# Weight casts, z buffers, causal masks and last rows rearranged in an attention and expert kernel

**Trace summary.** One profiled execution on the slowest core, in us unless ns is written; L12 is line 12 of the kernel. 1 busy time (PEld: TensorE's weight loads), 2 busy tenths in 40 slices (PEclk: granted clock), 3 DMA queues, 4 the chain that ended last, 5 costly groups with the idle time before them and its releaser, 6 DMA issues.

```text
span 1128.2 us, 20632 instructions; the slowest of 8 cores (1123.6 to 1128.2 us)
## 1 busy us (share of the span) xinstructions
PE 919.8 (82%) x5697; PEld 352.7 (31%) x5784; DVE 683.0 (61%) x1043; ACT 667.1 (59%) x814; POOL 435.4 (39%) x399
## 2 busy tenths in 40 slices
PE   0818989989999887533898999999999778888865
PEld 0404444445445422110232333233333222222222
DVE  2439898899895566421663655345344655866673
ACT  2334646465455277532765676666667878886761
POOL 3225556555466686101121222111221515522465
PEclk9959999999999979765899999999999989999998
DMA  9982735536666899999756565655553999986871
GB/s 188 226 213 85 196 105 163 141 126 155 155 173 149 195 140 159 143 136 161 131 161 183 184 205 188 208 183 167 176 206 138 251 310 307 254 195 167 153 129 75
DMA packets 99881, 196.81 MB, mean 174 GB/s; under 512 B 14888, under 2 KB 50856, under 8 KB 99584
## 3 DMA queue, kind: packets, MB, share of 16 engines
q0 software_dynamic: 31120, 84.23, 35.5%
q1 hardware_dynamic: 68512, 111.00, 34.7%
q10 hardware_dynamic: 144, 0.26, 0.1%
HBM read 163.21 MB, written 63.77 MB: 201 GB/s over the span
## 4 chain that ended last, share of the span: by engine, by line
PE 59%; DMA 12%; SPq 8%; issue 7%; ACT 5%; DVE 5%; POOL 2%; DVEq 0%; ACTq 0%; POOLq 0%
PE ps L992 13%; PE ps L807 12%; PE ps L853 10%; PE ps L920 9%; PE ps L939 8%; DMA slots<-s_tokid,s_idx 4%; DMA s_we<-yslots,s_idx 4%; PE ps L955 4%; ACT s_sb L1177 3%; SPq L587 3%; PE ps L977 2%; DMA xnrows<-s_sb 2%; SPq L676 1%; DMA yslots<-s_early 1%; PE ps L785 1%
## 5 line engine op out<-in xcount | busy, mean ns | idle before, releaser
L1177 ACT ACTIVATE s_sb<-ps 128x1024 bf16<-128x1024 f32 (+2 forms) x454 | 401.7, 932 | 141.6 <-PE ps L920 138.1
L920 PE MATMUL ps<-s_sb 64*128 64x512 bf16 (+3 forms) x1232 | 195.1, 367 | 57.4 <-ACT s_sb L1177 24.4
L939 PE MATMUL ps<-s_sb 128*64 128x512 bf16 (+3 forms) x1232 | 182.5, 378 | 54.0 <-ACT s_sb L1199 47.5
L807 PE MATMUL ps<-s_we 128*128 128x512 bf16 x747 | 172.9, 383 | 3.6 <-ACT s_we L1128 1.2
L992 PE MATMUL ps<-s_we,s_sb 128*128 x588 | 161.1, 384 | 6.3 <-issue 4.2
L1527 DVE CAST s_sb<-ps 128x1024 bf16<-128x1024 f32 x73 | 89.3, 1224 | 117.2 <-PE ps L920 116.1
L1529 DVE TENSOR_TENSOR s_sb<-s_sb 128x1024 bf16<-128x1024 bf16 (+3 forms) x186 | 122.5, 658 | 19.7 <-DVE s_sb L1519 0.5
L853 PE MATMUL ps<-s_we 128*128 128x512 bf16 x496 | 116.8, 390 | 2.1 <-DVE s_we L1327 0.8
L920 PEld LDWEIGHTS ps<-s_sb 64*128 64x128 bf16 x1232 | 54.1, 94 | 199.0 <-issue 193.9
L1756 POOL TENSOR_TENSOR s_sb<-s_we 128x512 bf16<-128x512 f32 x64 | 80.4, 1277 | 91.9 <-DVE s_we L1327 91.7
L1327 DVE SCALAR_TENSOR_TENSOR s_we<-ps,s_bkT,s_we 128x512 f32<-128x512 f32 x128 | 88.7, 744 | 33.2 <-ACT s_sb L1148 32.7
(11 more groups left out here) (132 smaller groups left out, 961.1 us busy)
## 6 DMA issues: line engine op xcount, KB each, us to landing
s_we<-x SPq DMA_DIRECT2D x44, 512.0 KB, 9.7
s_we<-we POOLq DMA_DIRECT2D x16, 1024.0 KB, 33.1
s_sb<-kvsp SPq DMA_DIRECT2D x8, 2048.0 KB, 16.2
s_sb<-kvsp SPq DMA_DIRECT2D x8, 1536.0 KB, 11.5
yslots<-s_sb POOLq DMA_DIRECT2D x20, 512.0 KB, 4.0
yslots<-s_early POOLq DMA_DIRECT2D x19, 512.0 KB, 4.2
s_we<-rope SPq DMA_DIRECT2D x8, 1024.0 KB, 11.1
kvsp<-s_sb SPq DMA_DIRECT2D x32, 256.0 KB, 7.5
```

What stands on the lines that cost most here:

```text
L807: mm = E.matmul(ptri[n % 3][:, eo * 512:(eo + 1) * 512], w[c // 4][:, c % 4 * D + ki * 128: c % 4 * D + ki * 128 + 128], xnT[g % 2][:, ki ...
L920: mm = E.matmul(bank(slot[i][0] + u)[:, off:512], kv[load_of[n]][64 * u:64 * u + 64, at:at + 128], qT[n % 4][64 * u:64 * u + 64, off:512], ...
L939: mm = E.matmul(pz[64 * u:64 * u + 64, off:512], kv[load_of[n]][:, at + u * 64:at + u * 64 + 64], pat[i % NPAT][:, u * 512 + off:(u + 1) * ...
L1177: E.activation(both_heads(pat[i % NPAT], off), pair(i, off), AF.Square).then_inc(s_act, 1)
```

**Starting point.**

- time, median of 3 runs: 1128.09 us (lowest 1126.77)
- profiled execution: 1129.71 us, span of its slowest core 1128.2 us
- spans of the cores: 1123.6 to 1128.2 us, granted clock 0.926 to 0.941
- TensorE busy: 919.8 us, 82%
- VectorE, ScalarE, GpSimd busy: 61%, 59%, 39%
- 60 to 420 us (projections): TensorE 315.32 of 360 us, granted clock 0.93, DMA share 0.62
- 420 to 460 us (first steps): TensorE 26.36 of 40 us, granted clock 0.88, DMA share 0.99
- 460 to 540 us: TensorE 36.82 of 80 us, granted clock 0.66, DMA share 1.00
- 540 to 700 us: TensorE 148.53 of 160 us, granted clock 0.97, DMA share 0.61
- 1090 to 1128 us: TensorE 20.61 of 38 us, granted clock 0.82

**Computes.**

```python
xn = _layernorm(x)                                  # x: (4, 4096, 1024)
q, k, v = split(xn @ Wq.T + bq), split(xn @ Wk.T + bk), split(xn @ Wv.T + bv)
q = _apply_rope(_rmsnorm(q, norm_w), cos, sin)      # 16 heads of 64
k = _apply_rope(_rmsnorm(k, norm_w), cos, sin)
scores = jnp.einsum('bqhd,bkhd->bhqk', q, k)
pattern = jnp.square(scores / D_HEAD) * causal
z = jnp.einsum('bhqk,bkhd->bqhd', pattern, v).reshape(B, S, D_MODEL)
s = xn + z @ Wo.T
logits = xn @ gate_w.T + gate_b                     # top 2 of 8 experts
gate_score = softmax(where(keep > 0, logits, -inf))
g = silu(sum_e gate_score_e * (xn @ expert_w_e + expert_b_e))
out = x + s * g
```

**Change tried.**

- Casts of weight blocks 8 and 9 move one group of tokens ahead in the projections, and those of blocks 10, 11, 12 and 6 come into the projections too. The nine that are left are issued every eighth group from group 2 (13, every sixth group, before).
- The first twelve units use six z buffers, four of them in the tensor `early`; then two, as before. The semaphores of the gathered rows go from 12 to 6, and so rows 6 to 11 are gathered between the output rows and not all at once.
- GpSimd's masks (`"P"`) are gone. Instead a diagonal block may be squared by ScalarE and then masked by VectorE (`"M"`).
- Expert work starts at group 96, the load of the slot table at group 72 (44 before), the first gathers at 80 (60 before), the output projection at 238.
- The first seven head pairs' products of rows 12 to 14 are issued between the last three groups instead of behind them, and ScalarE's row 14 in group 320.

```diff
-CH_FROM, CH_TO = 88, 206
-O_FROM, O_TO = 240, 316
+CH_FROM, CH_TO = 96, 206
+O_FROM, O_TO = 238, 316
...
-                        act += 1.02
+                        act += 2.2
...
-                    masked = max(pool, by_a + 0.1) + 0.8
-                    if mask and i < 2 * CH_FROM and masked < by_v + 0.4:
-                        who.append("P")
-                        act, pool = by_a, masked
-                        freed["S", i], ready[i] = by_a + 0.1, masked + 0.1
+                    late = max(dve, by_a + 0.1) + 0.35
+                    if mask and late < by_v:
+                        who.append("M")
+                        act, dve = by_a, dve + 0.35
+                        freed["S", i], ready[i] = by_a + 0.1, late + 0.5
...
+    ZEARLY = 12
...
+    last_xn_at[NB] = [RCO - 2]
...
-        zst = [sb2[:, 26656 + 512 * i:27168 + 512 * i] for i in range(2)]
+        zst = ([sb2[:, 26656 + 512 * i:27168 + 512 * i] for i in range(2)]
+               + [early[:, 512 * i:512 * i + 512] for i in range(4)])
...
+        def z_buf(n):
+            if n < ZEARLY:
+                return n % 6, n // 6
+            return n % 2, ZEARLY // 6 + (n - ZEARLY) // 2
...
         def z_place(E, n):
             qg, w = units[n]
             if n < NZ:
-                if n >= 2:
-                    E.wait_ge(s_zout[n % 2], 16 * (n // 2))
-                return zst[n % 2]
+                i, before = z_buf(n)
+                if before:
+                    E.wait_ge(s_zout[i], 16 * before)
+                return zst[i]
...
-                if b == 44:
+                if b == CH_FROM - 24:
                     E.wait_ge(s_sca, 16 * 2 * RCO)
                     E.dma_start(
                         out=sidx[:, :].rearrange("p (k o) -> p k o", o=2),
...
+            def pe_tail_row(E, i):
+                for half in range(2):
+                    wait_bank(E, last_held[tail_bank(i, half)])
+                    for hp in range(C2 - 1):
+                        o_matmul(E, bank(tail_bank(i, half)),
+                                 ROWS_IN + i, half, hp)
...
+                if b == NB:
+                    E.wait_ge(s_zc, NQ - 1)
+                if b >= NB:
+                    pe_tail_row(E, b - NB)
                 pe_pieces(piece_at[b][1])
...
-            for rc in range(ROWS_IN + 2, RCO):
-                act_xn_row(E, rc)
+            act_xn_row(E, RCO - 1)
...
+        def dve_mask(E, i):
+            off, mask, who = steps[i][3:6]
+            if who == "M":
+                E.wait_ge(s_mk, 16)
+                E.wait_ge(s_act, int(n_act[i]))
+                P = both_heads(pat[i % NPAT], off)[:, :, 0:128]
+                E.tensor_tensor(
+                    P, P, masks[:, :].rearrange("p q -> p () q").broadcast_to(
+                        [128, 2, 128]), ALU.mult).then_inc(s_pm, 1)
...
+                if 1 <= b <= NB:
+                    dve_mask(E, 2 * b - 2)
+                    dve_mask(E, 2 * b - 1)
...
+                if tiles[n] in ((NG - 3, "K", 3), (NG - 2, "K", 0)):
+                    E.wait_ge(s_xn, RC - 4)
+                    cast_block(E, 8 if g == NG - 3 else 9)
                 if tiles[n] in ((NG - 2, "K", 3), (NG - 1, "K", 0)):
                     E.wait_ge(s_xn, RC)
-                    cast_block(E, 8 if g == NG - 2 else 9)
+                    cast_block(E, 10 if g == NG - 2 else 11)
+                if tiles[n] == (NG - 1, "K", 2):
+                    E.wait_ge(s_rot, 4 * (NKQ - 4))
+                    E.wait_ge(s_add, 2 * (NKQ - 4))
+                    cast_block(E, 12)
+                if tiles[n] == (NG - 1, "V", 0):
+                    E.wait_ge(s_pj, 2 * (NT - 8))
+                    cast_block(E, 6)
...
-            cast_at = {2 + 6 * i: j for i, j in enumerate(
-                (10, 11, 6, 12, 13, 14, 15, 0, 1, 2, 3, 7, 5))}
+            cast_at = {2 + 8 * i: j for i, j in enumerate(
+                (13, 14, 15, 0, 1, 2, 3, 7, 5))}
...
-                if b == 60:
+                if b == CH_FROM - 16:
```

More of the change, by code:

```diff
@@ L181, in plan @@
     def plan():
-        pe = act = dve = pool = 0.0
+        pe = act = dve = 0.0
         ready, freed, av_end, z_end = {}, {}, {}, {}
@@ L327, in build_program @@
     NZ = (NQG - 1) * C2
+    ZEARLY = 12
+    assert z_at[ZEARLY - 1] + 4 < group_of[0]
     assert first_y < z_at[NZ] and group_of[NLAST] >= first_y
@@ L346, in build_program @@
                        for s in steps])
-    n_masked = np.cumsum([s[5] == "P" for s in steps])
+    n_masked = np.cumsum([s[5] == "M" for s in steps])
     n_own_sq = np.cumsum([s[5] == "V" for s in steps])
@@ L505, in build_program @@
         s_zc, s_pm = sem("z_copied"), sem("masked")
-        s_zout = [sem(f"z_stored{i}") for i in range(2)]
+        s_zout = [sem(f"z_stored{i}") for i in range(6)]
         s_xg = [sem(f"ld_xs{i}") for i in range(2)]
@@ L510, in build_program @@
         s_mb, s_mo = sem("bias_tile"), sem("o_half")
-        s_g1 = [sem(f"ld_first{i}") for i in range(12)]
-        s_g2 = [sem(f"ld_second{i}") for i in range(12)]
+        s_g1 = [sem(f"ld_first{i}") for i in range(6)]
+        s_g2 = [sem(f"ld_second{i}") for i in range(6)]
         s_ca, s_cv = sem("chunk_out_act"), sem("chunk_out_dve")
@@ L593, in store_z @@
             E.wait_ge(s_zc, n + 1)
+            i = z_buf(n)[0]
             E.dma_start(out=zsp_d[w, :, qg * 512:(qg + 1) * 512],
-                        in_=zst[n % 2]).then_inc(s_zout[n % 2], 16)
+                        in_=zst[i]).then_inc(s_zout[i], 16)
         def store_rows(E, k):
@@ L624, in wait_row_free @@
             else:
-                E.wait_ge(s_vm, 2 * RC)
+                for i in range(2, 6):
+                    E.wait_ge(s_zout[i], 16 * (ZEARLY // 6))
         def y1_half(rc, half):
@@ L648, in load_z @@
             for i in range(2):
-                E.wait_ge(s_zout[i], 16 * (NZ // 2))
+                E.wait_ge(s_zout[i], 16 * z_buf(NZ + i)[1])
+            for i in range(2, 6):
+                E.wait_ge(s_zout[i], 16 * (ZEARLY // 6))
             E.dma_start(out=zall[w][:, 0:NZ // C2 * 512],
@@ L930, in pe_av @@
                 E.wait_ge(s_act, int(n_act[i]))
-            elif who == "P":
+            elif who == "M":
                 E.wait_ge(s_pm, int(n_masked[i]))
@@ L1219, in act_silu @@
             else:
-                E.wait_ge(s_g2[rc % 12], 16 * (rc // 12 + 1))
+                E.wait_ge(s_g2[rc % 6], 16 * (rc // 6 + 1))
             E.activation(y1[rc], y1[rc], AF.Silu).then_inc(s_sil, 1)
@@ L1543, in dve_chunk @@
                 if k < ROWS_IN:
-                    E.wait_ge(s_g2[k], 16)
+                    E.wait_ge(s_g2[k % 6], 16 * (k // 6 + 1))
                     E.tensor_tensor(y1_half(k, half), p, y1_half(k, half),
@@ L1646, in cast_block @@
                         ).then_inc(s_we, 16)
[L1648 to L1656, removed]
         def gather_rows(E, k):
@@ L1669, in gather_sum @@
             if second:
-                E.wait_ge(s_g1[rc % 12], 16 * (rc // 12 + 1))
+                E.wait_ge(s_g1[rc % 6], 16 * (rc // 6 + 1))
             elif rc >= ROWS_IN:
@@ L1678, in gather_sum @@
                     ap=idx[:, i:i + 1], axis=0), **add
-            ).then_inc(s[rc % 12], 16)
+            ).then_inc(s[rc % 6], 16)
         def pool_rest(E, rc):
@@ L1771, in gpsimd_program @@
             E.wait_ge(s_rt, RT_IDX)
-            cast_at = {2 + 6 * i: j for i, j in enumerate(
-                (10, 11, 6, 12, 13, 14, 15, 0, 1, 2, 3, 7, 5))}
+            cast_at = {2 + 8 * i: j for i, j in enumerate(
+                (13, 14, 15, 0, 1, 2, 3, 7, 5))}
             for b in range(len(chunk_at)):
-                if b < NB:
-                    pool_mask(E, 2 * b)
-                    pool_mask(E, 2 * b + 1)
                 if b in cast_at:
@@ L1824, in gpsimd_program @@
                         load_xc(E, rc)
[L1825 to L1829, removed]
+                    for rc in range(3, 6):
+                        gather_sum(E, rc, False)
+                    for rc in range(3, 6):
+                        gather_sum(E, rc, True)
             for rc in range(ROWS_IN):
                 pool_row(E, rc)
+                if rc < 6:
+                    gather_sum(E, rc + 6, False)
+                if 1 <= rc < 7:
+                    gather_sum(E, rc + 5, True)
                 if 5 <= rc < 9:
```

**Outcome.** New time over old: 0.9847, so faster.

The changed kernel took 1116.53 us (median of 4 runs, lowest 1113.26) where the kernel before took 1129.38 us on the same chip: a ratio of 0.9847, 95% interval 0.9804 to 0.9889. That is faster by 1.5% (the two medians alone give 1.1%), well short of the forecast. Executions in which half of the cores ran slower at a lower granted clock, or which took over 1.5% more than the fastest of their kernel, are left out of every ratio but not of the medians; the profiled execution of the kernel with the later table load, further down, was disturbed in this way on its cores 4 to 7. The profiled execution of the changed kernel took 1113.26 us.

The account below looks back on a forecast made before the run. In the first attention steps TensorE was taken to be held by z copies waiting for stores that free two z buffers, not by its own work. Sum: 1128 - 47 + 7 + 2 + 2 - 3 = 1089 us, range 1075 to 1108.

Parts of the forecast that it names:

- The waits behind z copies go: First attention steps: six z buffers remove nearly all of TensorE's 47.5 us idle behind ScalarE's z copies; minus 47 us.
- The slot table's load still blocks the queue, give back 7 us: SyncE's queue, 28 groups later: slow table load delays a q load, 24 us slack against 32 us; plus 7 us.
- 2 us for casts that crowd the last projections: End of the projections: casts moved there, where DMA was busy 0.62 of the time, cost 2 us.
- 2 us for denser expert work: Expert work starts eight groups later, packed denser while TensorE is nearly full: costs 2 us.
- 3 us in the tail: Kernel end: heads of last rows fill TensorE's 2.04 and 1.63 us waits, earlier row 14 helps GpSimd; saves 3 us.
- The strongest other side: First attention steps: DMA engines, not z buffers, limit; q and key loads come late, 20 us won, 1108 us.

**Why the prediction was wrong.**

The forecast was 1089 us, 1075 to 1108, and faster by over 2%; the kernel takes 1113 to 1117 and is faster by 1.5%. The direction was right, the size was not.

**Main cause of the measured outcome.** In the kernel before, the load of the slot table blocked SyncE's queue, in which the q loads and z stores stand behind it. The queue first waited 10.6 to 25.0 us for the scatters that fill the table, and then the issue behind the load took 31.9 to 36.4 us on the eight cores, while weight casts were under way. In the changed kernel the first wait is gone and the issue takes 3.7 to 6.1 us. This short issue needs both moves: with the casts put back it took 23.8 to 49.8 us, with the casts alone moved 10.5 to 31.3, with the table's load alone moved 28.3 to 40.3 (cores 0 to 3), with only the six z buffers 32.3 to 37.5, and with the last two casts left out of the changed kernel 0.32.

The progress of a core can be read from its z stores; a unit is four query blocks of two heads, and units 6, 13 and 15 are stored early in the attention stage. With the casts put back, cores 4 to 7 took 93.7 us from unit 6 to unit 13, and 61.1 in the changed kernel. TensorE's waits for q there, with the casts put back, were 29.2 to 34.0 us, about the whole difference. But the same move of the casts made unit 6 of these cores 23.1 us later (475.5 us against 452.4), so that only 9.8 us of it were left at the end (1105.0 us against 1114.8).

In the times, 0.9935 of the kernel before is left with the casts put back, 0.9891 with the casts moved alone, 0.9926 with the table's load moved alone, 0.9942 with the z buffers alone, 0.9847 with all. By the mean of the eight cores the wins are 10.9, 14.3, 6.5, 6.2 and 22 us. The casts are the largest part, and the three parts alone already sum to 27 us, so no gain in time that needs two parts together is shown. Over the whole change and all cores, 11.9 us were lost up to unit 6, a third of the 34.2 won from there to unit 13.

Why a load of 39 KB takes 30 us can be read in part from the packets: from 488 to 520 us in the kernel before, GpSimd's queue (q0) and SyncE's (q1) moved

```profile
DMA packets 7106, 4.38 MB, mean 137 GB/s; under 512 B 4988, under 2 KB 4988, under 8 KB 7106
...
q0 software_dynamic: 2195, 4.34, 89.1%
q1 hardware_dynamic: 4911, 0.04, 13.1%
```

and from 514 to 527 us in the changed kernel

```profile
DMA packets 6076, 1.61 MB, mean 124 GB/s; under 512 B 5075, under 2 KB 5562, under 8 KB 6074
...
q0 software_dynamic: 528, 1.05, 55.9%
q1 hardware_dynamic: 5546, 0.54, 36.4%
```

The table is 39 tiles of 128 entries, 4992 tiny packets. Their own time is 13% of 32 us, 4 us; the casts' packets took 89%. In the changed kernel only 528 packets of GpSimd's queue are left. From its issue the table took 33.3 to 37.8 us to land on the cores of the kernel before, 9.9 to 12.2 in the changed kernel, and 5.2 to 5.8 with the last two casts left out. The Trainium skill, page "DMA: Bandwidth & Descriptors", section "Queues, rings and completion order", says that an engine goes round-robin between the queues that have work, packet by packet. The trace before agrees so far as both queues moved packets in the same 32 us (2195 beside 4911); no run here shows how many entries make one turn.

Point by point:

- *The waits behind z copies go.* Right in name: 47.5 us became 1.5 us on the slowest core. In the mean of the cores there were only 40.5 us to win, as cores 0 to 3 had 28.9 to 37.6. And the waits were taken for a lack of buffers. With six buffers and nothing else the wait only changed its name, to 39.8 us for one q load.
- *The slot table's load still blocks the queue, give back 7 us.* Missed to the good: no such wait, and few of the casts' packets were left by then. The forecast took 31.89 us as the load's own time; it depends on what shares the engines.
- *2 us for casts that crowd the last projections.* This is the step that failed, mis-sized. From 376 to 392 us, at the end of the projections, the DMA share of cores 4 to 7 was 1.08 to 1.09, and 0.75 to 0.85 with the casts put back; the forecast had looked at the mean of 0.62 over the whole stage. A load of k and v took 17.84 us to issue (0.47 before), and these cores waited 18 to 23 us for k, v and q. The price was 23.1 us by unit 6 on cores 4 to 7, nothing on cores 0 to 3 (477.9 us, and 480.5 with the casts put back), and 10.3 us in the mean. With the two casts next to the boundary left out, four cores stored unit 6 at 452 to 454 us and ended in the mean of each execution at 1083 to 1090 us, near the forecast's 1089; with two casts left out at the end of the row, the same cores stored it at 472 to 483 and ended at 1101 to 1103. So on these cores it is the casts in flight at the boundary that make the first loads late. On the other four cores unit 6 came late in all these kernels, and what held them is open.
- *2 us for denser expert work.* 3.2 us net, 8.8 won while the work is postponed and 12.0 lost while it is caught up, and 2.3 us more from unit 23 to the last scores, a term that was not in the sum. Whether the masks, the squares shifted to ScalarE or the output projection's earlier start causes those 2.3 us was not tried.
- *3 us in the tail.* From the last scores to the end 32.9 us became 27.6, a win of 5.3; read from the traces of all cores. Three kernels that keep the old tail have 32.9 to 33.4, and the one with the casts put back, which has the new tail, 27.9. The fill of the two waits and the earlier row 14 come together and were not parted.
- *The sum was made for one core.* In the profiled executions the cores spread over 4.6 us before and over 14.4 after, and the metric takes the last: 7.4 us above the mean instead of 2.1. That is 5 us of the miss by these two executions. It is in part chance: in two more executions of the changed kernel the last core was 9.0 and 11.4 us above the mean, but in twelve of the kernel before on the experiments' chip 3.6 to 8.6.
- *The strongest other side* said that late q and key loads would take the stores' place and leave 20 us, 1108 us. It was the better forecast, and late loads did come. Its reason, that the same bytes are the limit wherever they stand, does not hold: two casts fewer at the boundary brought four cores 20 us by unit 15, two casts fewer at the end of the row nothing.

From 1128.2 us, by the means of the cores: +11.9 - 34.2 + 3.2 + 2.3 - 5.3 = -22.1, and 5.3 back for the slowest core make 1111.4, the profiled span.

**What to carry to other kernels.**

When a buffer's release is late, look at what its release stands behind in the issuing queue before adding buffers: here the stall of the in-order queue passed to the next load. The transfer of thousands of tiny pieces was cheap alone (5.2 to 5.8 us to landing) and slow beside the casts (up to 56.9), so place such a one where the bulk traffic has ended. Bulk loads that were moved ahead of a phase boundary were paid by the first loads behind it: the mean DMA share of the stage before (0.62) hid this, the last 15 us of it showed it. And where all cores do the same, price the spread too.

**What was not expected of the hardware.**

- An issue on SyncE's queue, 0.32 us for most z stores, took up to 49.82 us right behind the slot table's load. The long issues end about when the table has landed: in the kernel before at 519.97 us, with the landing at 520.9, and in the changed kernel at 524.38 and 525.4.
- With the DMA engines full, ScalarE, and at times VectorE with it, stands in one group of four cores with no releaser in the core, up to 9.1 us at a time. In the kernel before (385 to 520 us) these stalls were 6.5, 16.4, 3.0 and 7.1 us in all on ScalarE of cores 0 to 3, in the changed kernel 13.6, 18.1, 9.1 and 14.3 us, and 0 on cores 4 to 7 of both, which in the changed kernel wait for named loads instead (17.9 to 23.1 us). In the two kernels with two casts fewer, on another chip, it was the other way round: 0 to 0.8 on cores 0 to 3, 10.5 to 27.8 on cores 4 to 7. The cause is open.
